# Attention row maxima: two of eight pairs of row groups per half taken from folded differences

## The chip, the cores and the metric

The kernel runs on the eight cores of one Trainium2 chip. Four cores work on one batch row each time: through the first three layers each of the four does the whole row, and in the last layer each does its own part of the tokens. No core sends anything to another. The metric is the device time of the slowest core in microseconds; smaller is better. A core has a TensorE (PE) for matrix products, a VectorE (DVE), a ScalarE (ACT), a GpSimd (POOL) and a SyncE (SP) that issues transfers. Products land in PSUM, eight banks of 128 x 512 f32; everything else lies in SBUF.

## The reference

Four conditioned layers follow each other on x (2 x 1024 x 256). Two of them, the second and the third, hold the attention that the change touches; it has 16 heads of 16 columns:

```python
# layer 1 (layer 2 is the same with quantized projections)
qkv = (h @ Wqkv + bqkv).reshape(B, L, 3, H, HD)
q, k, v = jnp.moveaxis(qkv, 2, 0)
attn = jnp.einsum('blhd,bmhd->bhlm', q, k) * HD ** (-0.5)
attn = jax.nn.softmax(attn, axis=-1)
out = jnp.einsum('bhlm,bmhd->blhd', attn, v).reshape(B, L, D)
```

The softmax needs the largest score of each query ahead of its exponentials. The first layer is a gated recurrence with a ternary MLP, and the last a single-head attention; both are left out here, as the change doesn't reach them.

## The kernel before

One core's attention over 1024 tokens is cut into eight **halves**: a half is 4 heads by 512 queries, `h = 0..7`. Two halves share a group of heads `i = h // 2`, whose queries and keys lie in one of three stacks (`q_st`, `k_st`; each a bf16 high part and its remainder, 48 rows per head, even heads on rows 0 to 47 and odd ones on rows 64 to 111, so that products of an even and an odd head use different halves of TensorE's rows).

Scores are computed twice. Once by rows (`row_scores`, L2680): 128 queries of one head by 512 of the 1024 keys, a **unit**, in one of the three banks of `RING`. VectorE reduces it to 128 maxima (`tile_max`, L2796). A half has 4 heads x 4 groups of 128 queries x 2 halves of the keys = 32 units. Two neighbouring columns of row groups, of an even and an odd head, are a **pair**; a half has eight pairs. The maxima are negated (L2807), transposed by TensorE (L2666), read by ScalarE (L2867) and sent by SyncE as a 49th row into `q_st`. Then the scores are computed again by keys (`key_scores`, L2710), with the maximum already subtracted, two heads at a time into banks 2 and 3 or 4 and 5. ScalarE takes exponentials of 128 x 1024 (`exps`, L2848), and TensorE multiplies them with the values (`values`, L2726, four heads side by side in columns). A **step** is 128 keys: two key products, two exponentials, two blocks of values; a half has eight steps. `read_outputs` (L2855), `turn_outputs` (L2735) and `normalize` (L2814, L2817) end a half.

Each engine runs its own program in order. What TensorE does in a step is written out in `STEP_ORDER`: keys, unit, keys, values of the step before, unit, unit, values, unit. The units of a step belong to the next half (`AHEAD_UNITS` is the lead). TensorE writes a unit's bank only when VectorE has read what stood there three items before, and the banks of a key product only when ScalarE has read them one step before.

The first half can't be hidden so. Its maxima are taken ahead of the first step in another way: for each of its eight pairs `spread` (L2695) puts the difference between the scores of the first 512 keys and of the last 512 into the key products' banks, as four products, the second two with negated keys (`minus_k`, made once by VectorE, L2822). ScalarE writes its Relu to `above` (L2878). A unit over the last 512 keys then gives the maximum of all 1024 by one fused add-and-max on VectorE (L2793): b + relu(a - b) = max(a, b). Between these units TensorE does products that nobody reads, which keep it in use (L2744).

GpSimd copies the values of the next group into `v_st` (L2642) and splits the later stages' weights (`later_weights`); in layer 1 ScalarE copies nine pieces of weights (L2872), one per step from the ninth step on.

Of the kernel before, what the change touches and what calls it, by code (L numbers as in the profile page):

```python
# [19 lines left out]
ALU = mybir.AluOpType  # L20
# [5 lines left out]
P = 128  # L26
# [2396 lines left out]
STEP_UNITS = UNITS // TB  # L2423
STEP_ORDER = (("keys", 0), "tile", ("keys", 1), ("values", 0), "tile", "tile", ("values", 1), "tile")
# [4 lines left out]
FIRST_PAIRS = FIRST_UNITS // 2  # L2429
LOWEST = -3.0e38  # L2430

WARM_ROWS, WARM_FIRST, WARM_UNIT, WARM_TURN, WARM_END = 20, 10, 1, 3, 10
AHEAD_UNITS = 14
TURN_BEHIND = 4

FIRST_FILLS = ("pair",) * 2 + ("unit",) + ("unit", "unit", "pair") * (FIRST_PAIRS - 2) + ("unit",) * 3
# [60 lines left out]
def attention(nc, m, S, io, layer):  # L2497
# [25 lines left out]
    above = a.f32(FIRST_PAIRS, 2, HALF)  # L2523
# [7 lines left out]
    units = FIRST_UNITS + (NH - 1) * UNITS  # L2531

# [3 lines left out]
    def unit_at(u):  # L2536

        if u < FIRST_UNITS:
            return 0, first_col(*divmod(u, 2)), 1
        h, n = divmod(u - FIRST_UNITS, UNITS)  # L2540
        two, half, odd = n // 4, n // 2 % 2, n % 2
        return h + 1, (2 * (two // TQ) + odd) * TQ + two % TQ, half

    def last_of(h):
        return FIRST_UNITS + h * UNITS
# [4 lines left out]
    done, last_turn = 0, steps  # L2550
    for step in fills:
        upto = min(FIRST_UNITS + STEP_UNITS * (step + 1) + AHEAD_UNITS, units)
        if step == last_turn:
            fills[step].append(("turn", NH - 1))
        for u in range(done, upto):
            fills[step].append(("unit", u))
            h, n = divmod(u - FIRST_UNITS, UNITS)
            if u >= FIRST_UNITS and n + 1 == (TURN_BEHIND if h else 2):
                fills[step].append(("turn", h))
            if u == units - 1:  # L2560
                last_turn = step + 1
# [6 lines left out]
    def fills_of(step):  # L2568
        return list(fills[step])

# [19 lines left out]
    def ring_bank(x):  # L2590
        return RING[slot_of[x] % len(RING)] * BANK

# [3 lines left out]
    with nc.Block() as block:  # L2596
# [27 lines left out]
        def _(pool):  # L2624
# [5 lines left out]
            for i in range(NG):  # L2630
                if i == 2:
                    add_output_bias(pool, m, layer)
# [13 lines left out]
                ins.then_inc(v_copied.sem, 1)  # L2646

        @block.tensor
        def _(pe):
            def fill(x):  # L2650
# [1203 lines left out]
```

## Time and profile before

| | us |
|---|---|
| median of 2 runs (928.33 to 930.62) | 929.48 |
| profiled execution, its own time | 931.48 |
| its span, slowest core (core 4; the others 921.0 to 928.8) | 929.9 |
| attention of layer 1, first fused maximum to last exponential | 292.6 to 477.1 |
| attention of layer 2, the same | 597.1 to 780.1 |
| eight steps of a settled half | 20.9 to 21.3 |

The two attention stages take some 368 of the 930 us. Within them the work repeats every half, so one half, once read closely, stands for most of the time. Numbers of busy time come from one profiled execution. Matrix products are pipelined and their ends are modelled, so a busy TensorE isn't necessarily a full one: the starts of successive instructions tell more.

### The profile page before, as it was taken

How to read it: one execution, taken by the hardware profiler on the slowest of the kernel's cores; microseconds unless marked ns; L12 is line 12 of the kernel's file. 1: busy time of each engine (PE TensorE's matmuls, PEld its weight loads, DVE VectorE, ACT ScalarE, POOL GpSimd, SP SyncE). 2: the span in 40 equal slices, each digit the busy share in tenths (PEclk: the TensorE clock that was granted, in tenths of full speed). 3: DMA queues.
4: the chain of work that ended last, by engine and by line, in shares of the span. 5: the costliest groups of instructions: out<-in, count | busy, mean ns of one | idle time of the engine just before them, and what ended most of it. 6: DMA issues, size and time to landing. Idle time of an engine off the chain costs nothing. (4 is left out here: it accounts for less than half of the span.)

```text
span 929.9 us, 16557 instructions; the slowest of 8 cores (921.0 to 929.9 us)
## 1 busy us (share of the span) xinstructions
PE 676.8 (73%) x5133; PEld 337.3 (36%) x5148; DVE 657.8 (71%) x1373; ACT 537.5 (58%) x674; POOL 256.6 (28%) x246
## 2 busy tenths in 40 slices
PE   1234574244768999999975895899999998465775
PEld 0112333122534333333343384533333334244464
DVE  3676756786775899999517467689999952787523
ACT  5877863136834388777861633447777786264332
POOL 1121326435644004000002743400540000354343
PEclk9997777557978799999996997889999999778898
DMA  8994000030034101000002103310100000211000
GB/s 263 334 319 165 0 1 1 0 124 24 1 104 108 35 2 35 2 2 2 2 2 72 75 2 108 114 36 2 36 1 2 2 2 2 68 79 41 1 1 12
DMA packets 18468, 50.77 MB, mean 55 GB/s; under 512 B 3904, under 2 KB 10957, under 8 KB 15950
## 3 DMA queue, kind: packets, MB, share of 16 engines
q1 hardware_dynamic: 18376, 49.70, 16.7%
q8 instruction: 45, 0.74, 0.3%
q14 instruction: 39, 0.32, 0.1%
q10 hardware_dynamic: 8, 0.00, 0.0%
HBM read 45.16 MB, written 4.47 MB: 53 GB/s over the span
## 5 line engine op out<-in xcount | busy, mean ns | idle before, releaser
L2848 ACT ACTIVATE arena<-ps 128x1024 f32<-128x1024 f32 x256 | 247.6, 1022 | 78.9 <-PE ps L2710 78.6
L2796 DVE TENSOR_REDUCE arena<-ps 128x1 f32<-128x512 f32 x448 | 276.2, 683 | 16.1 <-PE ps L2680 13.8
L2726 PE MATMUL ps<-arena 128*32 128x256 f32 x2048 | 160.7, 394 | 3.5 <-ACT arena L2848 1.4
L2680 PE MATMUL ps<-arena 48*128 48x512 bf16 x480 | 155.3, 396 | 3.1 <-DVE arena L2793 1.7
L2710 PE MATMUL ps<-arena 49*128 49x512 bf16 x512 | 116.4, 386 | 4.7 <-ACT arena L2848 4.2
L2680 PEld LDWEIGHTS ps<-arena 48*128 48x128 bf16 x480 | 41.1, 94 | 130.8 <-issue 127.7
L2010 POOL TENSOR_TENSOR arena<-arena,neghalf 128x4 f32<-128x4 f32 (+1 forms) x12 | 16.9, 1406 | 244.1 <-DVE arena L1973 110.7
L2144 PE MATMUL ps<-arena,w 128*128 128x512 bf16 (+1 forms) x236 | 58.7, 409 | 19.9 <-DVE arena L2136 18.2
L2726 PEld LDWEIGHTS ps<-arena 128*32 128x32 f32 x2048 | 43.6, 108 | 71.5 <-issue 66.1
L2642 POOL COPY arena<-arena 128x64 f32<-128x64 f32 x64 | 11.7, 239 | 166.2 <-PE ps L2726 166.0
L1399 PE MATMUL ps<-ident,arena 128*128 128x128 f32 x108 | 20.0, 343 | 48.0 <-DVE arena L1295 18.1
L1787 PE MATMUL ps<-ident,arena 128*128 128x128 f32 x160 | 25.3, 310 | 35.8 <-PEq L1230 9.7
L2144 PE MATMUL ps<-w,arena 128*128 128x256 bf16 x380 | 45.4, 280 | 5.2 <-DVE arena L2283 1.5
L2144 PEld LDWEIGHTS ps<-arena,w 128*128 128x128 bf16 x244 | 26.7, 111 | 49.2 <-issue 33.9
L2144 PEld LDWEIGHTS ps<-w,arena 128*128 128x128 bf16 x380 | 38.0, 101 | 12.0 <-issue 6.4
L1813 PE MATMUL ps<-w,arena 128*128 128x512 bf16 x91 | 28.9, 461 | 16.2 <-DVE arena L1633 9.7
L2710 PEld LDWEIGHTS ps<-arena 49*128 49x128 bf16 x512 | 30.0, 94 | 28.6 <-issue 23.2
L2814 DVE RECIPROCAL arena<-ps 128x16 f32<-128x16 f32 x16 | 4.0, 251 | 49.7 <-PE ps L2735 49.7
L1787 PEld LDWEIGHTS ps<-ident,arena 128*128 128x128 f32 x160 | 20.9, 162 | 43.5 <-issue 43.4
L157 PE MATMUL ps<-ident 128*128 128x128 f32 x270 | 32.9, 277 | 4.7 <-PEq L2197 3.5
L1399 PEld LDWEIGHTS ps<-ident,arena 128*128 128x128 f32 x108 | 16.3, 179 | 51.5 <-issue 51.0
L2130 ACT ACT_TABLE_LOAD x6 | 7.7, 1283 | 46.1 <-PE ps L1399 43.3
(396 smaller groups left out, 1224.7 us busy)
## 6 DMA issues: line engine op xcount, KB each, us to landing
arena<-in_ada_w SPq DMA_DIRECT2D x6, 1536.0 KB, 21.4
arena<-in_w SPq DMA_DIRECT2D x7, 1024.0 KB, 11.7
arena<-qk SPq DMA_DIRECT2D x72, 64.0 KB, 2.2
qk<-arena SPq DMA_DIRECT2D x16, 256.0 KB, 2.5
arena<-in_cond_w SPq DMA_DIRECT2D x1, 3584.0 KB, 12.5
arena<-in_w SPq DMA_DIRECT2D x3, 768.0 KB, 8.6
arena<-in_w SPq DMA_DIRECT2D x1, 2048.0 KB, 25.2
arena<-in_ada_w SPq DMA_DIRECT2D x1, 1792.0 KB, 9.5
```

What stands on the lines that cost most here:

```text
L157: nc.tensor.transpose(m.ps[:, bank * BANK:bank * BANK + P], m.ident[:, :], m.ident[:, :])
L1399: mm = nc.tensor.transpose(m.ps[:, bank + t * P:bank + (t + 1) * P], src[:, t, k * P:(k + 1) * P], m.ident[:, :])
L1787: mm = nc.tensor.transpose(m.ps[:, bank + t * P:bank + (t + 1) * P], src[:, t, :], m.ident[:, :])
L1813: mm = nc.tensor.matmul(m.ps[:, base + j * BANK:base + (j + 1) * BANK], ints[:, c % 2, k, t * P:(t + 1) * P], w_up[:, k, cols], start=(k = ...
L2010: pool.tensor_tensor(rstd[:, c % 2, 0:n], ve[:, c % 2, 0:n], m.neghalf[:, 0:n], ALU.pow).then_inc(rstd_ready.sem, 1)
L2144: mm = nc.tensor.matmul(out, lhs, rhs, start=(j == 0), stop=(j == n - 1))
L2642: ins = pool.tensor_copy(v_st[:, i % 2, t, :, 0:HD], v[:, b * TB + t, hg * HG * HD:(hg + 1) * HG * HD].rearrange("p (j d) -> p j d", j=HG))
L2680: return nc.tensor.matmul(m.ps[:, bank:bank + BANK], q_st[rows, s, j // 2, q * P:(q + 1) * P], k_st[rows, s, j // 2, half * BANK:(half + 1 ...
L2710: mm = nc.tensor.matmul(m.ps[:, bank:bank + BANK], k_st[rows, s, r, t * P:(t + 1) * P], q_st[rows, s, r, q * HALF:(q + 1) * HALF], start=T ...
L2726: mm = nc.tensor.matmul(m.ps[32 * j:32 * j + 32, PV_BANK + cols.start:PV_BANK + cols.stop], v_st[:, h // 2 % 2, t, j, :], prob[:, step % S ...
L2796: nc.vector.tensor_reduce(maxes[:, h % 2, col, half:half + 1], m.ps[:, bank:bank + BANK], AX.X, ALU.max).then_inc(maxed.sem, 1)
L2848: nc.scalar.activation(prob[:, step % SLOTS, 2 * r:2 * r + 2, :].rearrange("p j n -> p (j n)"), m.ps[:, (2 + 2 * r) * BANK:(4 + 2 * r) * B ...
```

## The change

Two pairs of each later half, the fourth and the eighth (`FOLDED`), and the first four pairs of the second half (`AHEAD_PAIRS`) are taken in the way of the first half: four products of differences (`spread`), a Relu on ScalarE (`relu`), and two fused units on VectorE in place of four plain ones. The differences go into the key products' banks, which key products and pairs now use in turn (`score_slot`, `score_bank`). In each half a pair stands in the second and in the sixth step (`PAIR_STEPS`), between two units in the middle of the step; its units follow some steps later. The units per step are now 4, 5, 3, 2, 3, 5, 3, 3 (`STEP_UNITS`), 28 per half in place of 32, and 24 stand ahead of the first step in place of 30. GpSimd negates the keys of the later groups (`negative_keys`). Ahead of the first step TensorE does one unread product (`warm_rows`) behind each tile and eight at the end, into the outputs' bank.

```diff
-STEP_ORDER = (("keys", 0), "tile", ("keys", 1), ("values", 0), "tile", "tile", ("values", 1), "tile")
+STEP_ORDER = (("keys", 0), "tile", ("keys", 1), ("values", 0), "tile", "pair", "tile", ("values", 1), "tile")
...
+AHEAD_PAIRS = 4
+EARLY_PAIRS = ROW_PAIRS + AHEAD_PAIRS
+FOLDED = (3, 7)
+PAIR_STEPS = {1: (1, 7), 5: (2, 3)}
+STEP_UNITS = (4, 5, 3, 2, 3, 5, 3, 3)
...
-FIRST_FILLS = ("pair",) * 2 + ("unit",) + ("unit", "unit", "pair") * (FIRST_PAIRS - 2) + ("unit",) * 3
+FIRST_FILLS = ("pair",) * 2 + ("tile",) + ("tile", "tile", "pair") * (EARLY_PAIRS - 2) + ("tile",) * 4
...
+    def score_bank(x):
+        return (2 + 2 * (score_slot[x] % 2)) * BANK
...
+    def negative_keys(eng, i):
+        whole = HALF_ROWS + SHIFT
+        return eng.tensor_scalar(minus_k[0:whole, :, :], k_st[0:whole, i % STACKS, :, HALF:L], -1.0, None, ALU.mult)
...
+                if i:
+                    if i == 1:
+                        add_output_bias(pool, m, layer)
+                    pool.wait_ge(*stack_in[i % STACKS].upto(loaded(i % STACKS, i // STACKS + 1)))
+                    pool.wait_ge(*pair_mm.upto(pair_of[2 * i - 1, FOLDED[-1]] + 1))
+                    negative_keys(pool, i).then_inc(negated.sem, 1)
...
+            def wait_scores_read(x):
+
+                if score_slot[x] >= 2:
+                    what, j = scores[score_slot[x] - 2]
+                    pe.wait_ge(*{"pair": pair_read, "keys": exped}[what].upto(j + 1))
...
+            def warm_rows(n):
+
+                for _ in range(n):
+                    nc.tensor.matmul(m.ps[:, PV_BANK:PV_BANK + HALF], q_st[0:SHIFT, 0, 0, 0:P], k_st[0:SHIFT, 0, 0, 0:HALF],
+                                     start=True, stop=True)
...
+                    elif what == "pair":
+                        if pair_in(step) is not None:
+                            spread(("pair", pair_in(step)))
...
-                if h == 0:
-                    dve.wait_ge(*pair_read.upto(u // 2 + 1))
-                    more = above[:, u // 2, u % 2, :]
+                if folded:
+                    n, odd = folded
+                    dve.wait_ge(*pair_read.upto(n + 1))
+                    more = above[:, n % ROW_PAIRS, odd, :]
...
+            def relu(n):
+                x = ("pair", n)
+                act.wait_ge(*pair_mm.upto(n + 1))
+                if n >= ROW_PAIRS:
+                    act.wait_ge(*maxed.upto(folded_pairs[n - ROW_PAIRS][2]))
+                bank = score_bank(x)
+                nc.scalar.activation(above[:, n % ROW_PAIRS, :, :].rearrange("p j n -> p (j n)"), m.ps[:, bank:bank + L],
+                                     ACT.Relu).then_inc(pair_read.sem, 1)
...
-            for pair in range(FIRST_PAIRS):
...
+            for n in range(EARLY_PAIRS - 2):
+                relu(n)
             act.wait_ge(*qk_out1.upto(0))
-            for x in early:
-                if x[0] == "turn":
-                    read_maxima(x[1])
+            read_maxima(0)
+            for n in range(EARLY_PAIRS - 2, EARLY_PAIRS):
+                relu(n)
             for step in range(steps):
                 exps(step)
+                if pair_in(step) is not None:
+                    relu(pair_in(step))
```

TensorE, one step of the first half. L2710 is a key product, L2680 a unit, L2726 a product with the values. Before:

```order
L2710 MATMUL ps<-arena 128x512 [waits exped]
L2710 MATMUL ps<-arena 128x512
L2680 MATMUL ps<-arena 128x512 [waits maxed]
L2710 MATMUL ps<-arena 128x512 [waits exped]
L2710 MATMUL ps<-arena 128x512
L2726 MATMUL ps<-arena 32x256 [waits exped]
L2726 MATMUL ps<-arena 32x256 x3
L2680 MATMUL ps<-arena 128x512 [waits maxed] x2
L2726 MATMUL ps<-arena 32x256 x4
L2680 MATMUL ps<-arena 128x512 [waits maxed]
```

After, the second step of the first half, from its second key product on (L2748 is a key product, L2709 a unit, L2733 a product of a pair, L2764 one with the values):

```order
L2748 MATMUL ps<-arena 128x512 [waits exped]
L2748 MATMUL ps<-arena 128x512
L2764 MATMUL ps<-arena 32x256 [waits v_copied,exped]
L2764 MATMUL ps<-arena 32x256 x3
L2709 MATMUL ps<-arena 128x512 [waits maxed]
L2733 MATMUL ps<-arena 128x512 [waits exped]
L2733 MATMUL ps<-arena 128x512
L2733 MATMUL ps<-arena 128x512 [waits negated]
L2733 MATMUL ps<-arena 128x512
L2709 MATMUL ps<-arena 128x512 [waits maxed]
L2764 MATMUL ps<-arena 32x256 x4
L2709 MATMUL ps<-arena 128x512 [waits maxed] x2
```

The pair's four products stand between the two middle units, behind a wait for an exponential, and the step has five units.

ScalarE, two steps of layer 1's second half. L2848 is an exponential, L2872 a copy of weights. Before:

```order
L2848 ACTIVATE arena<-ps 128x1024 [waits st_mm,pv_mm]
L2848 ACTIVATE arena<-ps 128x1024 [waits st_mm]
L2872 ACTIVATE w<-arena 128x512 [waits next_in_up]
L2848 ACTIVATE arena<-ps 128x1024 [waits st_mm,pv_mm]
L2848 ACTIVATE arena<-ps 128x1024 [waits st_mm]
L2872 ACTIVATE w<-arena 128x512 [waits next_in_up]
```

After (L2894 is an exponential, L2884 a Relu, L2918 a copy of weights):

```order
L2894 ACTIVATE arena<-ps 128x1024 [waits st_mm,pv_mm]
L2894 ACTIVATE arena<-ps 128x1024 [waits st_mm]
L2884 ACTIVATE arena<-ps 128x1024 [waits pair_mm,maxed]
L2918 ACTIVATE w<-arena 128x512 [waits next_in_up]
L2894 ACTIVATE arena<-ps 128x1024 [waits st_mm,pv_mm]
L2894 ACTIVATE arena<-ps 128x1024 [waits st_mm]
L2918 ACTIVATE w<-arena 128x512 [waits next_in_up]
```

The Relu stands between the step's exponentials and the copy, ahead of the next step's exponentials.

TensorE, around the transposes of the first maxima, ahead of the first step. L2680 is a unit, L2744 an unread product, L2663 a transpose. Before:

```order
L2680 MATMUL ps<-arena 128x512 [waits maxed]
L2744 MATMUL ps<-arena 128x512 [waits pair_read]
L2744 MATMUL ps<-arena 128x512
L2744 MATMUL ps<-arena 128x512 [waits pair_read]
L2744 MATMUL ps<-arena 128x512 x5
L2663 MATMUL ps<-ident,arena 4x128 [waits maxed,neg_ready]
L2663 MATMUL ps<-ident,arena 4x128 x3
L2744 MATMUL ps<-arena 128x512 [waits pair_read]
```

After (L2709 is a unit, L2779 an unread product, L2694 a transpose, L2733 a product of a pair):

```order
L2709 MATMUL ps<-arena 128x512 [waits maxed]
L2779 MATMUL ps<-arena 128x512
L2694 MATMUL ps<-ident,arena 4x128 [waits maxed,neg_ready]
L2694 MATMUL ps<-ident,arena 4x128 x3
L2779 MATMUL ps<-arena 128x512
L2733 MATMUL ps<-arena 128x512 [waits pair_read]
L2733 MATMUL ps<-arena 128x512
L2733 MATMUL ps<-arena 128x512 [waits negated]
L2733 MATMUL ps<-arena 128x512
L2709 MATMUL ps<-arena 128x512 [waits maxed]
```

One unread product stands behind each tile now, and two more pairs follow the transposes.

## Rows read from the trace of the kernel before

**Rows 1.** The page's table of engines: busy us, share of the span, instructions.

```profile
PE 676.8 (73%) x5133; PEld 337.3 (36%) x5148; DVE 657.8 (71%) x1373; ACT 537.5 (58%) x674; POOL 256.6 (28%) x246
```

**Rows 2.** Stretches: both starts, halves, and steps without units; columns in the first line.

```profile
core 4: us, PE busy (x) PEld busy (x) DVE busy (x) ACT busy (x) POOL busy (x), PEclk, DMA share, GB/s
292.60:313.40 20.80, 19.69 (x102) 7.73 (x102) 18.14 (x46) 7.45 (x9) 8.20 (x20) 0.75 0.26 69
319.00:325.00 6.00, 6.00 (x47) 1.21 (x44) 4.16 (x7) 3.61 (x4) 0.00 (x0) 0.62 0.01 3
...
313.40:336.00 22.60, 22.14 (x180) 6.45 (x177) 19.92 (x35) 15.62 (x18) 0.00 (x0) 0.85 0.02 6
336.00:357.10 21.10, 20.84 (x199) 6.96 (x197) 20.32 (x37) 20.04 (x27) 0.00 (x0) 1.00 0.04 11
...
378.20:399.40 21.20, 20.81 (x200) 7.01 (x197) 20.33 (x37) 16.16 (x19) 0.00 (x0) 1.00 0.01 2
...
456.70:475.20 18.50, 16.00 (x186) 6.28 (x184) 0.68 (x2) 17.52 (x20) 0.00 (x0) 1.00 0.01 2
...
617.70:638.90 21.20, 20.74 (x180) 6.40 (x177) 19.75 (x35) 15.61 (x18) 0.00 (x0) 0.92 0.03 10
```

**Rows 3.** Instructions by line and shape: count, busy us, mean ns, idle before.

```profile
L2796 DVE TENSOR_REDUCE arena<-ps 128x1 f32<-128x512 f32 x448 | 276.2, 683 | 16.1 <-PE ps L2680 13.8
L2848 ACT ACTIVATE arena<-ps 128x1024 f32<-128x1024 f32 x256 | 247.6, 1022 | 78.9 <-PE ps L2710 78.6
...
L2793 DVE CUSTOM_DVE_ANT_0 arena<-ps,arena 128x512 f32<-128x512 f32 x32 | 20.4, 688 | 5.4 <-PE ps L2680 2.9 <-ACT arena L2878 2.0
```

**Rows 4.** VectorE in order of time: start, us, instruction, count.

```profile
414.88 7.42 DVE L2796 TENSOR_REDUCE arena<-ps 128x1 f32<-128x512 f32 x12 [0.34 <-PE ps L2680]
...
598.34 0.69 DVE L2793 CUSTOM_DVE_ANT_0 arena<-ps,arena 128x512 f32<-128x512 f32 x1
...
598.95 0.69 DVE L2793 CUSTOM_DVE_ANT_0 arena<-ps,arena 128x512 f32<-128x512 f32 x1
```

**Rows 5.** TensorE in order of time, a step that nothing held back.

```profile
406.57 0.63 PE L2735 MATMUL ps<-ident,arena 128*128 128x128 f32 x4
407.13 0.39 PE L2710 MATMUL ps<-arena 49*128 49x512 bf16 x2
...
407.88 0.64 PE L2726 MATMUL ps<-arena 128*32 128x256 f32 x8
408.45 0.39 PE L2680 MATMUL ps<-arena 48*128 48x512 bf16 x2
408.77 0.64 PE L2726 MATMUL ps<-arena 128*32 128x256 f32 x8
409.34 0.39 PE L2680 MATMUL ps<-arena 48*128 48x512 bf16 x1
```

**Rows 6.** ScalarE and TensorE in order of time, idle time and its end in brackets.

```profile
407.67 1.94 ACT L2848 ACTIVATE arena<-ps 128x1024 f32<-128x1024 f32 x2 [1.39 <-PE ps L2710]
...
456.69 3.77 ACT L2848 ACTIVATE arena<-ps 128x1024 f32<-128x1024 f32 x4 [0.21 <-PE ps L2710]
...
460.78 1.94 ACT L2848 ACTIVATE arena<-ps 128x1024 f32<-128x1024 f32 x2 [0.33 <-PE ps L2710]
...
462.87 0.39 PE L2710 MATMUL ps<-arena 49*128 49x512 bf16 x2 [0.52 <-ACT arena L2848]
```

**Rows 7.** GpSimd in layer 2's attention, in order of time.

```profile
666.38 1.89 POOL L2158 TENSOR_SCALAR arena<-arena 128x2048 f32<-128x2048 f32 x1 [0.15 <-POOL w L2159]
668.43 7.09 POOL L2159 TENSOR_SCALAR w<-arena 128x2048 bf16<-128x2048 f32 x1 [0.15 <-POOL arena L2158]
```

**Rows 8.** ScalarE's second, third and fourth pair of exponentials in layer 1.

```profile
315.55 1.94 ACT L2848 ACTIVATE arena<-ps 128x1024 f32<-128x1024 f32 x2 [0.23 <-PE ps L2710]
319.31 1.94 ACT L2848 ACTIVATE arena<-ps 128x1024 f32<-128x1024 f32 x2 [1.82 <-PE ps L2710]
323.32 1.94 ACT L2848 ACTIVATE arena<-ps 128x1024 f32<-128x1024 f32 x2 [2.08 <-PE ps L2710]
```

More of the change, by code:

```diff
@@ L2529, in attention @@
     steps = NH * TB
-    units = FIRST_UNITS + (NH - 1) * UNITS
     def first_col(pair, odd):
         return (2 * (pair // TQ) + odd) * TQ + pair % TQ
[L2536 to L2545, printed above, removed]
+    row_units, last_of, folded_pairs = [], [], []
+    for h in range(NH):
+        for pair in range(ROW_PAIRS):
+            folded = h == 0 or pair in FOLDED or (h == 1 and pair < AHEAD_PAIRS)
+            for half in (1,) if folded else (0, 1):
+                row_units += [(h, first_col(pair, odd), half, (len(folded_pairs), odd) if folded else None) for odd in range(2)]
+            if folded:
+                folded_pairs.append((h, pair, len(row_units)))
+        last_of.append(len(row_units))
+    units, n_pairs = len(row_units), len(folded_pairs)
+    pair_of = {(h, pair): n for n, (h, pair, _) in enumerate(folded_pairs)}
     fills = {step: [] for step in range(-1, steps)}
     done, last_turn = 0, steps
+    upto = 2 * EARLY_PAIRS
     for step in fills:
-        upto = min(FIRST_UNITS + STEP_UNITS * (step + 1) + AHEAD_UNITS, units)
+        if step >= 0:
+            upto = min(upto + STEP_UNITS[step % TB], units)
         if step == last_turn:
@@ L2569, in fills_of, with pair_in @@
         return list(fills[step])
+    def pair_in(step):
+        ahead, pair = PAIR_STEPS.get(step % TB, (NH, 0))
+        return pair_of.get((step // TB + ahead, pair))
+    scores = [("pair", n) for n in range(EARLY_PAIRS)]
+    for step in range(steps):
+        scores += [("keys", 2 * step), ("keys", 2 * step + 1)]
+        if pair_in(step) is not None:
+            scores.append(("pair", pair_in(step)))
+    score_slot = {x: n for n, x in enumerate(scores)}
+    def score_bank(x):
+        return (2 + 2 * (score_slot[x] % 2)) * BANK
     ring = [x for step in range(-1, steps) for x in fills_of(step)] + [("out", NH - 1)]
@@ L2750, in _ @@
                 if what == "pair":
-                    spread(pair)
+                    spread(("pair", pair))
                     pair += 1
```

95 lines of the change are left out of this document (41 added, 54 removed).

## The prediction

> **What bounds the kernel now.** I read the page's table of engines first, then the stretches of one half of attention side by side, then the single instructions. Over the whole span no engine is full: VectorE is busy for 71% of it [rows 1]. Only the two attention stages are touched, so what counts is their stretches. In a settled half (eight steps, 21.2, 21.1 us in the rows shown, 20.9 to 21.3 in all) VectorE is busy for 20.2 to 20.3 us and ScalarE for 16.2 [rows 2]. VectorE's work there is 32 maxima (TENSOR_REDUCE, 128x512). Alone one takes 683 ns [rows 3], but in a row they start every 0.61 us: twelve took 7.42 us, so (7.42 - 0.68) / 11 = 0.61 [rows 4]. That gives 32 x 0.61 = 19.5 us; the other 0.8 are the negation of the maxima and the two instructions that scale the outputs. A half is thus VectorE's work plus some 0.8 us in which it waits. The first half of the second layer lasts 21.2 as well; that of the first layer 22.6, at a granted clock of 0.85 [rows 2]. After the last maxima, ScalarE alone sets the pace: nine steps of two exponentials and one reading of outputs took 18.5 us [rows 2], so (18.5 - 0.5) / 9 = 2.0 us per step.
>
> **VectorE.** A folded pair needs two fused add-and-max instructions in place of four maxima. The fused one takes 688 ns [rows 3], and in a row they start every 0.61 us too (598.34, 598.95) [rows 4]. Two pairs per half take away 4 x 0.61 = 2.4 us: 20.3 becomes 17.9.
>
> **ScalarE.** It gains two Relus of 128x1024, which are as wide as the exponentials: 1022 ns alone [rows 3], and (3.77 - 1.02) / 3 = 0.92 where four ran in a row [rows 6]; I take 0.95. Busy time goes from 16.2 to 18.1. With the hand-over that the pace of 2.0 per two reads contains, the half needs (18 x 1.0) + 0.5 for the outputs + 0.2 for the maxima = 18.7. The Trainium skill ("ScalarE: Activation LUTs", Rules for kernel authors) would have relu and max on VectorE and not on ScalarE. By it the fold is no gain, and the time stays near 929; the rows speak against that, as VectorE is the fuller engine here, and rival C takes up what would make the rule right.
>
> **TensorE.** This is the engine that the page hides, since its busy time (20.8 of 21.2 [rows 2]) counts waiting inside a pipelined matmul. I take it from a stretch in which nothing held it back, from 407.13 to 409.34 [rows 5]: the two key products with a unit between them until the values start, 0.75; each block of values 0.57; two units between the blocks 0.32; the second block 0.57. That is 2.21 us for a step with four units, and the transposes of the outputs add 0.56 (406.57 to 407.13). Per half, TensorE needs 8 x 2.21 + 0.56 + about 0.2 for the maxima = 18.4 now, which VectorE hides.
> The change gives the eight steps 4, 5, 3, 2, 3, 5, 3, 3 units and the two with five units a pair as well. The four products of a pair stand between the units u, u in the middle of the step. Six products in place of two, on alternating halves of the rows, should take what five take in the key stretch, 0.75 for 0.32: +0.43. The fifth unit is +0.2, a missing one -0.1 (estimates from the 0.32 for two). The steps are then 2.2, 2.85, 2.65 (with the outputs), 2.0, 2.3 (with the maxima), 2.85, 2.1, 2.1: together 19.05. So TensorE becomes the fullest engine, ahead of ScalarE's 18.7 and VectorE's 17.9.
>
> **A half after.** The engines' floors are 19.05 at best. Step by step the latest engine is: 2.5 (ScalarE, reading outputs), 3.06 (VectorE, five units), 2.65, 2.0, 2.3, 3.06, 2.1, 2.1, together 19.8. On top comes a new wait: the pair may only be written when the first exponential of the step has been read. That exponential starts 0.54 us after its product (407.13 [rows 5] to 407.67 [rows 6]) and takes 1.02; some 0.2 later TensorE may go on (the last exponential ended at 462.72, the product started at 462.87 [rows 6]), so at 1.75, and TensorE arrives at about 0.64 + 0.57 + 0.16 = 1.4. Queued behind that wait on TensorE stand a unit, the second block of values, two units and the next key products, for which ScalarE waits. It lengthens a pair step from 3.06 to about 3.2. I take 20.0 us per half, so -1.05. The bounds are 18.7 (everything overlaps, as deep as ScalarE's pace allows) and 21.1 (nothing gained).
>
> **The second half of layer 1** is an exception: ScalarE also copies weights there and is busy for 20.0 of 21.1 us [rows 2]. Two Relus make it 21.9, and with 0.4 to 1.1 of hand-over it lasts 22.5: +1.4 (0.8 to 2.0).
>
> **The start.** From the first fused maximum to the first exponential 20.8 us pass, with VectorE busy for 18.1 [rows 2]. Four early pairs take the place of eight tiles by two fused units each, so 24 units stand there and not 30: up to 6 x 0.61 = 3.7 us less. Against it, two Relus are now queued on ScalarE behind the reading of the first maxima and the transfer it issues, the key products wait for these Relus, and TensorE gets a single warming product behind each of 25 tiles and eight more at the end. The granted clock over this stretch is 0.75 [rows 2], so partly 1.2 and partly 2.4 GHz; eight products of 0.2 to 0.4 us are 1.7 to 3.4 us on the path. I take -1.0 per attention, with -3.7 and +2 as bounds.
>
> **GpSimd** takes over the negation of the keys for three later groups, 112x1024 in bf16. No row shows that operation on it. Its TENSOR_SCALAR of 2048 columns took 1.89 us in one form and 7.09 in another [rows 7], so 0.9 to 3.6 us for 1024. It is queued behind the copies of the values and must be done between the second and the sixth step of a half, over 9 us; I take nothing on the path. In front of the later weights it delays these by the same 0.9 to 3.6 us plus a step; they are used after attention.
>
> **The sum.** Units are spread over 52 of 64 steps as before, so 6.5 halves per layer, less the exception: 12 halves x -1.05 = -12.6; the exception +1.4; two starts -2.0. Together -13.2. The profiled execution took 931.5 us (span 929.9), 2 us above the median 929.5; from it the sum gives 918.3, from the median **916**.
>
> **Rivals.**
> A. As summed: TensorE and the pair's wait set the halves at 19.4 to 20.6, and the time is 909 to 923. Chance 0.42.
> B. TensorE hides the pairs. Units run ahead in three banks, so VectorE's long and short steps even out, and halves last 18.7 to 19.2: 12 x -2.1 + 1.0 - 3.0 = -27, 902 us. For it: VectorE and ScalarE both fall below 19. Against it: TensorE's 19.05. Chance 0.24.
> C. ScalarE has no room where it matters. It waits 1.39 us for key products in one step of each half [rows 6] and about half a microsecond in the others; if these gaps stay where they are and the Relu comes on top, six steps stay at 2.45 and two last 3.2 to 3.4, which is 21.1 and more: 929 us. Against it: the gaps exist because VectorE holds TensorE up, and that load falls. Chance 0.14.
> D. Slower. The four products of a pair don't run two at a time, as each row half adds onto its own bank twice: 4 x 0.21 and a restart, 0.95 for the pair, behind the wait at 1.75. A pair step is then 1.75 + 0.95 + 0.2 + 0.57 + 0.4 = 3.9 us. With the six others at 13.7, two at 3.9 give 21.5, and at the rate of waits seen before (21.1 over 20.3) up to 22.3. The point from which the change loses is (21.1 - 13.7) / 2 = 3.7 per pair step. At +1.0 per half: 12 + 1.4 + 0 = 943 us, and 950 if the starts lose 2 to 3 us each as well. Chance 0.10.
> E. The clock at the start. After the first products the second and third steps took 3.76 and 4.01 us where 2.2 to 2.4 is usual [rows 8]; the granted clock was 0.62 from 319 to 325 [rows 2], so mostly 1.2 GHz, after a stretch in which TensorE waited for VectorE. If the warming products keep it at 2.4 GHz, layer 1 gains 1.8 + 2.0 beyond A, and layer 2, whose first half ran at 0.92 [rows 2], about half of that: 911 us. The Trainium skill ("TensorE: Matmul & The Clock Gate", Part 1) has the clock throttled by default and released by activity, which points to E; the fall here came while TensorE was in use but half idle, which agrees. Chance 0.10.
>
> **How the numbers follow.** About 2% (18.6 us) is what a measurement of this kernel can tell from no change; faster by it means under 910.9. That holds B (0.23), some of A (0.06) and of E (0.04): 0.33. Slower means over 948: the worse part of D, 0.05. The rest, 0.62, lies within 2%. Low end of the range: 901, which leaves out the third of B that ends near 18.7 per half (0.08). High end: 931, C with the starts no faster; D lies above it (0.10).
>
> **What would show it.** Right: in the profile after, a settled half of 20 us, VectorE at about 18 of it and no longer the one that is waited for, ScalarE at 18, pair steps of 3.1 to 3.3 us against 2.1 to 2.6 for the others, and a second half of layer 1 that is longer than the third. Halves under 19.3 would show B, halves of 21 with ScalarE idle as before C, pair steps over 3.7 D, no slow steps behind the first exponentials E. The forecast is wrong above all if six products between the values cost TensorE clearly more or less than 0.75 us.

## The result and the profile after

The changed kernel takes 943.99 us (median of 11 executions) against 930.81 for the kernel before, run beside it: a ratio of 1.0136 with an interval of 1.0106 to 1.0166. The forecast was 916, with 931 as its high end. The profiled execution took 933.95 us (span 931.7, cores 924.3 to 931.7), the quickest of all; what makes others some 10 us longer is looked at in the second half of this text. Ratios and means over executions leave out those in a slower state, in which a kernel is some per cent longer at a lower granted clock; medians hold them.

Engines of the slowest core, as in [rows 1], then groups as in [rows 3] with GpSimd's negation:

```profile
PE 683.3 (73%) x5198; PEld 335.2 (36%) x5198; DVE 626.2 (67%) x1375; ACT 573.2 (62%) x708; POOL 273.9 (29%) x252
```

```profile
L2894 ACT ACTIVATE arena<-ps 128x1024 f32<-128x1024 f32 x256 | 247.5, 1023 | 49.3 <-PE ps L2748 48.5
L2831 DVE TENSOR_REDUCE arena<-ps 128x1 f32<-128x512 f32 x312 | 199.9, 686 | 33.3 <-PE ps L2709 30.6 <-issue 0.3
L2828 DVE CUSTOM_DVE_ANT_0 arena<-ps,arena 128x512 f32<-128x512 f32 x100 | 65.2, 688 | 18.4 <-PE ps L2709 14.0 <-ACT arena L2884 4.0 <-issue 0.2
...
L2618 POOL TENSOR_SCALAR arena<-arena 112x1024 bf16<-112x1024 bf16 x6 | 16.6, 2774 | 36.9 <-PE ps L2733 36.9
```

VectorE lost 31.6 us of busy time. Its 68 fewer units at the forecast's 0.61 would have been 41; but they stand in a row less often, and one that stands alone counts with 0.69. It waits longer ahead of its maxima: 33.3 + 18.4 where it was 16.1 + 5.4 [rows 3], most of it for TensorE.

Stretches of core 1, columns as in [rows 2]: start, first and second half of layer 1, two settled halves.

```profile
291.10:312.00 20.90, 19.00 (x110) 7.98 (x106) 15.36 (x49) 12.61 (x14) 9.34 (x20) 0.88 0.31 82
312.00:335.10 23.10, 23.00 (x182) 6.29 (x180) 17.76 (x32) 17.84 (x20) 2.79 (x1) 0.81 0.01 1
335.10:357.50 22.40, 21.70 (x204) 6.95 (x201) 18.80 (x36) 21.76 (x29) 0.00 (x0) 1.00 0.03 9
379.40:401.25 21.85, 21.78 (x208) 6.98 (x209) 19.00 (x36) 18.30 (x21) 0.00 (x0) 1.00 0.01 2
401.25:422.68 21.43, 21.22 (x201) 6.80 (x201) 18.34 (x36) 18.19 (x21) 4.24 (x9) 1.00 0.01 2
```

VectorE (18.3) and ScalarE (18.2) are about as busy as forecast (17.9 and 18.1), yet the last of these halves lasts 21.4 and not 20.0, at full clock. TensorE in the second and third step of that half, in order of time as in [rows 5], then VectorE:

```profile
403.93 0.64 PE L2764 MATMUL ps<-arena 128*32 128x256 f32 x8 [0.20 <-ACT arena L2901]
404.50 0.39 PE L2709 MATMUL ps<-arena 48*128 48x512 bf16 x1
404.74 0.61 PE L2733 MATMUL ps<-arena 48*128 48x512 bf16 x4
405.17 0.37 PE L2709 MATMUL ps<-arena 48*128 48x512 bf16 x1
405.47 0.64 PE L2764 MATMUL ps<-arena 128*32 128x256 f32 x8
...
407.01 0.64 PE L2764 MATMUL ps<-arena 128*32 128x256 f32 x8
407.59 0.76 PE L2709 MATMUL ps<-arena 48*128 48x512 bf16 x2
408.28 0.64 PE L2764 MATMUL ps<-arena 128*32 128x256 f32 x8
```

```profile
404.99 1.35 DVE L2831 TENSOR_REDUCE arena<-ps 128x1 f32<-128x512 f32 x2 [0.27 <-PE ps L2709]
406.54 3.08 DVE L2831 TENSOR_REDUCE arena<-ps 128x1 f32<-128x512 f32 x5 [0.20 <-PE ps L2709]
```

In the pair step the middle block lasts 0.97 (404.50 to 405.47: unit 0.24, four products 0.43, unit 0.30), not 0.75. VectorE waits 0.27 and 0.20 meanwhile and then has five units in a row. In the next step two units take 0.69 (407.59 to 408.28) where 0.32 is usual: the second seems to wait for a bank that VectorE has not read, which narrow_max below puts to the test. The eight steps of the fifth half of layer 2, by the first exponentials (core 0):

| step | 1 | 2 (pair) | 3 (outputs) | 4 | 5 | 6 (pair) | 7 | 8 | sum |
|---|---|---|---|---|---|---|---|---|---|
| forecast | 2.5 | 3.2 | 2.65 | 2.0 | 2.3 | 3.2 | 2.1 | 2.1 | 20.05 |
| before | 2.42 | 2.56 | 3.32 | 2.42 | 2.62 | 2.72 | 2.52 | 2.67 | 21.25 |
| after | 2.42 | 3.24 | 3.17 | 2.21 | 2.42 | 3.26 | 2.59 | 2.22 | 21.53 |

Of the 1.48 us that this half lasts beyond the forecast, 1.01 lie in the two steps behind the pairs and only 0.10 in the pair steps. The step with two units, the fourth, lasts 2.21 like a step with four [rows 5]. Core 1 shows why: the single unit between the blocks of values takes 0.32 (410.76 to 411.08), as two do.

```profile
410.19 0.64 PE L2764 MATMUL ps<-arena 128*32 128x256 f32 x8
410.76 0.39 PE L2709 MATMUL ps<-arena 48*128 48x512 bf16 x1
411.08 0.64 PE L2764 MATMUL ps<-arena 128*32 128x256 f32 x8
411.65 0.39 PE L2748 MATMUL ps<-arena 49*128 49x512 bf16 x2
```

The theories for the long half: V, VectorE's backlog behind a pair step holds TensorE; T, TensorE's own chain through the pair is too long; S, ScalarE has no room for the Relu.

### The profile page after: what moved, and what is told of

It reads as the page before. It is cut to its first block and busy times, and to the rows that moved or that the text cites. A ratio compares the mean times of both kernels' runs of the same rounds, so it can differ in the third digit from the quotient of the medians.

```text
span 931.7 us, 16759 instructions; the slowest of 8 cores (924.3 to 931.7 us)
## 1 busy us (share of the span) xinstructions
PE 679.9 (73%) x5183; PEld 336.2 (36%) x5198; DVE 627.6 (67%) x1375; ACT 573.2 (62%) x708; POOL 273.5 (29%) x252
## 5 line engine op out<-in xcount | busy, mean ns | idle before, releaser
L2894 ACT ACTIVATE arena<-ps 128x1024 f32<-128x1024 f32 x256 | 247.4, 1022 | 46.7 <-PE ps L2748 45.8
L2831 DVE TENSOR_REDUCE arena<-ps 128x1 f32<-128x512 f32 x312 | 199.7, 685 | 30.6 <-PE ps L2709 27.8
L2764 PE MATMUL ps<-arena 128*32 128x256 f32 x2048 | 160.0, 393 | 2.6 <-ACT arena L2894 1.5
L2709 PE MATMUL ps<-arena 48*128 48x512 bf16 x412 | 134.5, 389 | 2.8 <-DVE arena L2828 2.4
L2748 PE MATMUL ps<-arena 49*128 49x512 bf16 x512 | 108.7, 387 | 4.7 <-ACT arena L2894 3.7
L2828 DVE CUSTOM_DVE_ANT_0 arena<-ps,arena 128x512 f32<-128x512 f32 x100 | 65.2, 688 | 18.8 <-PE ps L2709 17.2
L2144 PE MATMUL ps<-arena,w 128*128 128x512 bf16 (+1 forms) x236 | 58.6, 409 | 20.4 <-DVE arena L2136 18.2
L2764 PEld LDWEIGHTS ps<-arena 128*32 128x32 f32 x2048 | 43.8, 108 | 74.7 <-issue 70.4
L2709 PEld LDWEIGHTS ps<-arena 48*128 48x128 bf16 x412 | 32.9, 94 | 95.9 <-issue 91.4
L2884 ACT ACTIVATE arena<-ps 128x1024 f32<-128x1024 f32 x50 | 50.7, 1023 | 11.7 <-PE ps L2733 8.9
L1399 PE MATMUL ps<-ident,arena 128*128 128x128 f32 x108 | 20.0, 343 | 47.2 <-DVE arena L1295 18.1
L2748 PEld LDWEIGHTS ps<-arena 49*128 49x128 bf16 x512 | 28.7, 94 | 53.5 <-issue 45.6
L2733 PE MATMUL ps<-arena 48*128 48x512 bf16 x200 | 38.0, 397 | 1.5 <-ACT arena L2894 1.3
## 6 DMA issues: line engine op xcount, KB each, us to landing
arena<-in_ada_w SPq DMA_DIRECT2D x6, 1536.0 KB, 21.1
```

The source lines that it names most:

```text
L2144: mm = nc.tensor.matmul(out, lhs, rhs, start=(j == 0), stop=(j == n - 1))
L2709: return nc.tensor.matmul(m.ps[:, bank:bank + BANK], q_st[rows, s, j // 2, q * P:(q + 1) * P], k_st[rows, s, j // 2, half * BANK:(half + 1 ...
L2733: mm = nc.tensor.matmul(m.ps[:, bank:bank + BANK], q_st[rows, s, j // 2, at:at + P], keys, start=(n == 0), stop=(n == 1))
L2748: mm = nc.tensor.matmul(m.ps[:, bank:bank + BANK], k_st[rows, s, r, t * P:(t + 1) * P], q_st[rows, s, r, q * HALF:(q + 1) * HALF], start=T ...
L2764: mm = nc.tensor.matmul(m.ps[32 * j:32 * j + 32, PV_BANK + cols.start:PV_BANK + cols.stop], v_st[:, h // 2 % 2, t, j, :], prob[:, step % S ...
L2828: nc.vector.tensor_tensor_reduce(more, m.ps[:, bank:bank + BANK], more, 1.0, LOWEST, ALU.add, ALU.max, accum_out=maxes[:, h % 2, col, 0:1] ...
```

## The experiments

Of each profiled execution, over 8 cores and two attentions: start (first Relu to first exponential), first half, and the third to sixth halves; mean, and smallest to largest.

| kernel | ratio to before, interval | start | first half | halves 3 to 6 |
|---|---|---|---|---|
| before | 1 | 21.7, 19.5-22.8 | 21.4, 19.9-23.8 | 21.07 |
| after | 1.0136, 1.0106-1.0166 | 19.5, 18.5-21.2 | 22.7, 20.3-24.4 | 21.64 |
| after_again | 1.0139, 1.0116-1.0163 | 20.1, 18.7-30.1 | 23.7, 20.3-31.3 | 21.64 |
| early_only | 1.0141, 1.0081-1.0201 | 23.6, 18.2-30.0 | 21.8, 19.9-23.5 | 21.22 |
| even | 1.0082, 1.0042-1.0121 | 22.4, 18.8-30.1 | 22.4, 21.6-23.5 | 21.16 |
| pair_late | 1.0250, 1.0207-1.0293 | 19.6, 18.6-21.2 | 25.1, 21.3-30.8 | 22.31 |
| no_unread | 1.0057, 1.0030-1.0083 | 17.8, 16.3-19.0 | 23.5, 22.3-31.3 | 21.64 |
| early_no_unread | 0.9997, 0.9969-1.0025 | 18.4, 17.4-19.2 | 22.1, 21.3-23.4 | 21.24 |
| even_no_unread | 0.9967, 0.9944-0.9991 | 18.4, 17.3-19.2 | 22.3, 21.7-23.9 | 21.15 |
| units_first | 0.9971, 0.9951-0.9992 | 18.0, 16.3-19.0 | 22.5, 21.6-24.3 | 21.15 |
| one_pair | 0.9966, 0.9934-0.9997 | 17.7, 16.3-19.0 | 22.4, 21.6-24.0 | 21.15 |
| before_unread | 0.9983, 0.9950-1.0016 | 21.2, 19.7-27.7 | 21.4, 19.9-23.9 | 21.05 |
| late_halves | 0.9979, 0.9946-1.0012 | 21.1, 18.0-21.8 | 21.4, 20.0-23.7 | 21.15 |
| unit_late | 1.0004, 0.9959-1.0048 | 19.2, 17.6-28.3 | 20.3, 20.0-22.5 | 21.15 |

**after_again.** No edit.

> The changed kernel, as it is, once more. Its profile put a settled half at 21.4 to 21.5 us where 20.0 was forecast, and its slowest core at 931.7, while its timed runs had slowest cores of 935 to 946 and quickest ones of 918 to 927 in the same execution. Theory P (place: the spread comes from stretches whose length differs from core to core, the starts and first halves, through the granted clock): settled halves 21.5 on every core again, first halves anywhere from 20 to 24.5, and the core that is latest has its loss there. Rival Q (the profiled execution was special): some settled halves above 22 on the latest core. Time 938 to 948 either way.

945.06 us. Settled halves are the same on every core, but for one to 0.01 us; there P held, not Q. On three of sixteen occasions a stretch is long, beyond P's 20 to 24.5: one start of 30.1 and two first halves of 29.4 and 31.3. Core 1's start and the first eight us of its half, then the same of core 5, columns as in [rows 2]:

```profile
591.10:599.10 8.00, 8.00 (x33) 2.86 (x30) 4.78 (x14) 3.99 (x4) 7.64 (x19) 0.50 0.43 100
599.10:621.20 22.10, 22.10 (x80) 7.53 (x77) 11.85 (x35) 8.79 (x10) 0.12 (x1) 0.50 0.14 37
621.20:629.20 8.00, 7.91 (x46) 1.85 (x44) 5.54 (x9) 5.70 (x6) 2.57 (x1) 0.57 0.01 2
```

```profile
586.80:594.80 8.00, 7.54 (x52) 3.49 (x49) 6.84 (x23) 6.54 (x7) 7.60 (x20) 1.00 0.48 113
594.80:605.90 11.10, 10.29 (x61) 4.30 (x58) 8.52 (x29) 6.11 (x7) 1.31 (x1) 0.91 0.21 54
605.90:613.90 8.00, 7.91 (x38) 1.74 (x36) 5.51 (x9) 5.51 (x6) 2.54 (x1) 0.50 0.11 30
```

The same instructions: 30.1 us at a granted clock of 0.50 (1.2 GHz), 19.1 near 1.00. TensorE is busy throughout in the slow one, VectorE for 16.6 of 30.1. Some 2 us ahead of its first product TensorE had stood idle for 4.55 us; that alone isn't the reason, as a start behind 3.84 us of idle time began at 1.00 (even, core 7) and one behind 1.51 at 0.50 (early_only, core 0). In the slow start one early pair takes 2.13 us from unread product to unread product (594.66 to 596.79). Two unread products, two of the pair and one unit use the even heads' rows in that time, one behind the other every 0.43:

```profile
594.66 0.63 PE L2779 MATMUL ps<-arena 48*128 48x512 bf16 x1
...
596.79 0.63 PE L2779 MATMUL ps<-arena 48*128 48x512 bf16 x1
```

**early_only.** The early pairs and unread products alone.

```diff
-FOLDED = (3, 7)
+FOLDED = ()
-STEP_UNITS = (4, 5, 3, 2, 3, 5, 3, 3)
+STEP_UNITS = (4,) * 8
```

> Only the four early pairs and the new warming products of the change; every later half has 32 plain units again, four per step, and GpSimd negates nothing. All theories: settled halves back at 21.1 (20.9 to 21.3), second half of layer 1 at 21.2. If the timed loss of the change (13 us) sits in the folded pairs of the later halves (12 halves by 0.4 and 1.4 for the second half of layer 1 give 6, plus a spread of unknown cause), the time is 925 to 929, below the kernel before, as the starts are 1 to 3 us shorter each. If it sits in the new warming and the start (first halves at 22 to 24 through the clock), the time is 934 to 940 though all settled halves are 21.1.

946.44 us, above both ranges of the expectation, with settled halves of 21.2: the start alone can lose what the change loses. Six of sixteen starts last 30.0. Its spans run from 916.4 to 950.6 us in one execution.

**even.**

```diff
-STEP_UNITS = (4, 5, 3, 2, 3, 5, 3, 3)
+STEP_UNITS = (4, 4, 3, 3, 3, 4, 4, 3)
```

> The changed kernel with 4, 4, 3, 3, 3, 4, 4, 3 units per step in place of 4, 5, 3, 2, 3, 5, 3, 3: the fifth unit of a pair step stands one step later. Theory V (VectorE gets its units late in a pair step, has a backlog of three banks at its end, and holds TensorE by 0.37 us in the middle of the next step): pair steps fall from 3.25 to 3.0 to 3.1, the step after may stay at 3.1 and 2.6 or gain 0.1, and a half lasts 20.9 to 21.2. Theory T (the six products between the two blocks of values and the wait for the exponential ahead of them are what is long, VectorE is not): the same number of products stands in a half, so 21.4 to 21.5. Theory S (ScalarE's Relu takes its whole length because the next key products wait for it): 21.5 too, with ScalarE idle before exponentials as after the change (46.7 us).

941.44 us. The step behind the first pair falls from 3.17 to 2.78, that behind the second from 2.59 to 2.39 (with a unit more), the pair steps, for which V had 3.0 to 3.1, stay at 3.23 and 3.26, and most halves last 21.0. V held for the steps behind, not for the pair steps. In the step behind, the two units take 0.31 (404.75 to 405.06):

```profile
404.17 0.64 PE L2764 MATMUL ps<-arena 128*32 128x256 f32 x8
404.75 0.39 PE L2709 MATMUL ps<-arena 48*128 48x512 bf16 x2
405.06 0.64 PE L2764 MATMUL ps<-arena 128*32 128x256 f32 x8
```

**pair_late.**

```diff
-... ("values", 0), "tile", "pair", "tile", ("values", 1), "tile")
+... ("values", 0), "tile", "tile", ("values", 1), "tile", "pair")
```

> The changed kernel with the four products of a pair at the end of their step, behind the second block of values, in place of between the two units in the middle. The wait for the step's first exponential is long over there, and the middle block is two units as in every step. Theory T (products and wait in the middle are what is long): the middle block falls from 0.97 and 1.14 us to 0.32, the end grows by 0.45, and a half gains 0.4 to 0.8: 20.7 to 21.1. Theory V (VectorE's backlog): units come more evenly, the hold of 0.37 in the next step goes as well, so 20.4 to 20.9. Theory S (ScalarE): the Relu starts later against its exponentials and the next key products wait longer for it, so 21.5 or more.

T and V missed: 952.53 us, pair steps mostly 3.6 to 3.7, halves 22.2 to 22.6. What S said of this run came: ScalarE stands idle for 0.85 us ahead of the Relu (the pair's products run from 406.09 to 406.90), and the next step's second key product then waits for the Relu:

```profile
407.06 1.02 ACT L2884 ACTIVATE arena<-ps 128x1024 f32<-128x1024 f32 x1 [0.85 <-DVE arena L2831]
```

```profile
408.23 0.39 PE L2748 MATMUL ps<-arena 49*128 49x512 bf16 x2 [0.73 <-ACT arena L2884]
```

So the place in the middle is the better one for ScalarE.

**no_unread, early_no_unread, even_no_unread.** The changed kernel, early_only and even, each with

```diff
-WARM_UNIT, WARM_LAST = 1, 8
+WARM_UNIT, WARM_LAST = 0, 0
```

> The changed kernel without any of the unread products ahead of the first step (the one behind each tile and the eight at the end). In the traces so far a start takes 18.5 to 21 us where its first eight us ran at a granted clock of 1.00, and 30 us where it ran at 0.50 throughout; in the kernel before, starts that began at 0.50 to 0.83 took 22 to 23. Theory K (at 1.2 GHz the unread products fill TensorE: per early pair four products, two units and two unread ones took 2.14 us against VectorE's 1.25): starts that begin at 0.50 now last 20 to 23 us, none 30, and the time falls to 930 to 937, with a smaller spread of the cores. Theory W (they are what keeps or brings back 2.4 GHz): more starts at 0.50 and first halves of 28 to 31 us on more cores, time 944 to 955.

> The four early pairs alone (later halves with 32 plain units), and without the unread products ahead of the first step. Under theory K starts of 18 to 22 us with first halves of 20 to 23.5 leave the settled halves of before, 21.1 to 21.4: 924 to 931, at or below the kernel before. Under theory W: 940 or more, as in the run with the early pairs alone and the unread products (946).

> The changed kernel with 4, 4, 3, 3, 3, 4, 4, 3 units per step and without the unread products. Settled halves 20.9 to 21.3 as measured with that order of units, second half of layer 1 at 21.9, third at 21.5. Under theory K 926 to 933, which is the kernel before within 0.5%; under theory W 940 or more.

937.56, 932.26 and 928.35 us. By the ratios they gain some 8, 13 and 11 us on the same kernels with the products, and no start is above 19.2. K held in its mechanism, though two of the three times lie just above its ranges and starts at 0.50 are shorter than its 20 to 23. W's times fall, but not all that it says of the clock: over the whole start the granted clock is 0.74, 0.61 and 0.61 in the mean of the cores, against 0.92 to 0.94 (the changed kernel), 0.77 (early_only) and 0.82 (even) with the products. The products do go with a higher clock in most starts; they cost more than it brings. One first half in no_unread still lasts 31.3, at 0.54, so such a half doesn't need the unread products. even_no_unread is below both kernels, 0.9967 with all of its interval under 1: some 3 us. Core 0 of even_no_unread, start and first eight us of the half:

```profile
294.80:302.80 8.00, 7.97 (x36) 3.16 (x32) 6.27 (x19) 5.95 (x6) 7.59 (x20) 0.50 0.53 106
302.80:313.90 11.10, 10.51 (x45) 3.44 (x41) 8.83 (x30) 6.72 (x9) 1.59 (x1) 0.50 0.09 25
313.90:321.90 8.00, 7.98 (x49) 1.84 (x46) 5.96 (x11) 5.54 (x6) 2.52 (x1) 0.56 0.32 67
```

It too runs at 0.50 throughout and lasts 19.1, not 30: the clock did not change, the work to be done at it did.

**narrow_relu.**

```diff
-... m.ps[:, bank:bank + L], ACT.Relu)
+... m.ps[:, bank:bank + n_cols], ACT.Relu)   # n_cols = L // 4 for steady pairs
```

> The changed kernel, but the Relus of the steady pairs read and write only the first 256 of 1024 columns (the maxima of the rest of those pairs are then not the reference's). ScalarE's work in a pair step falls from 2.96 us to about 2.2. Theory S (ScalarE's third read sets the pair step): pair steps fall from 3.25 to 2.5 to 2.8, and a half to 20.2 to 20.7. Theory T (TensorE's chain through the six products between the values sets it, 0.97 to 1.14 us for that block where 0.75 was forecast): pair steps stay at 3.1 to 3.25 and a half at 21.2 to 21.5. Theory V (VectorE's backlog) says nothing of the pair step, but the steps behind it stay at 3.1 to 3.2 and 2.5 to 2.6.

939.35 us in one execution. Pair steps 3.24 and 3.26, halves 21.42 to 21.94, as with the whole Relu. S falls for the place in the middle: ScalarE only waits longer, 0.93 in place of 0.29.

```profile
400.72 1.96 ACT L2894 ACTIVATE arena<-ps 128x1024 f32<-128x1024 f32 x2
402.67 0.38 ACT L2884 ACTIVATE arena<-ps 128x256 f32<-128x256 f32 x1
403.98 1.94 ACT L2894 ACTIVATE arena<-ps 128x1024 f32<-128x1024 f32 x2 [0.93 <-PE ps L2748]
```

**narrow_max.**

```diff
-... m.ps[:, bank:bank + BANK], AX.X, ALU.max)
+... m.ps[:, bank:bank + BANK // 2], AX.X, ALU.max)
```

> The changed kernel, unread products and all, but the plain maxima read only 256 of their 512 columns (the maxima are then not the reference's): VectorE's work on a plain unit falls from 0.61 to about 0.35 us. Theory V (VectorE's backlog at the end of a pair step holds TensorE by 0.37 us in the middle of the step behind): the steps behind the pairs fall from 3.17 to 2.8 and from 2.59 to 2.2, pair steps stay at 3.2, a half lasts 20.6 to 20.9. Rival (they are long for TensorE's own work): 21.4 as before.

The steps behind the pairs are 2.80 and 2.22, and the other six are as before to 0.01; halves last 20.7 to 21.2 (936.43 us in the profiled execution, with a start of 30.0 on one core). The two units take 0.32 again (407.53 to 407.85). So 0.74 of a half's 1.5 us beyond the forecast is VectorE's backlog; the rest isn't.

```profile
406.96 0.64 PE L2764 MATMUL ps<-arena 128*32 128x256 f32 x8
407.53 0.39 PE L2709 MATMUL ps<-arena 48*128 48x512 bf16 x2
407.85 0.64 PE L2764 MATMUL ps<-arena 128*32 128x256 f32 x8
```

**units_first, one_pair.** Both from even_no_unread.

```diff
-... ("values", 0), "tile", "pair", "tile", ("values", 1), "tile")
+... ("values", 0), "tile", "tile", "pair", ("values", 1), "tile")
```

one_pair has besides FOLDED = (7,) and 4, 4, 3, 3, 4, 4, 4, 4 units.

> The kernel of the run before with 4, 4, 3, 3, 3, 4, 4, 3 units and without the unread products, but the four products of a pair stand behind both middle units in place of between them, still ahead of the second block of values. In the pair steps so far the middle block of TensorE lasts 0.97 us (unit 0.24, four products 0.43, unit 0.30) or 1.14 with a wait of 0.17 for the exponential, where two units in a row take 0.32. Theory T (TensorE's chain through the pair step sets its 3.25 us, and 0.23 of it comes from parting the two units): the block falls to 0.75, the wait goes, a pair step lasts 3.0 and a half 20.4 to 20.6; 13 halves by 0.45 are 6 us, so 921 to 925. Theory X (the pair's four products cost what they cost wherever they stand, or the Relu that comes 0.3 later makes the next key products wait, as with the pair at the end of the step): pair steps 3.2 or longer, a half 21.0 or more, 928 to 933.

> As the kernel with the pair behind both middle units, but only one pair per half is folded (the one of the second step), the other is taken by four plain units again: 4, 4, 3, 3, 4, 4, 4, 4 units per step, 30 per half. If what a fold gains comes from the step behind it that loses a unit (the step with the outputs, 3.3 in the kernel before and 2.8 with three units) the first fold gains more than the second: steps 2.4, 3.0, 2.8, 2.2, 2.6, 2.7, 2.5, 2.4 make 20.6, as with two folds or below, 921 to 926. If VectorE's total work decides, the half is longer by 1.2 us less what it waited, 21.0 to 21.3 and 928 to 932.

In units_first the block falls to 0.77 (399.12 to 399.89) and a pair step to 3.03, as T has it, but the steps behind rise from 2.78 to 2.98 and from 2.39 to 2.60, as a key product there now waits for the Relu. That is the wait that X named, and T's half of 20.4 to 20.6 and its 921 to 925 us missed: a half stays at 21.0 and the time at 927.63. one_pair: 2.42, 3.03, 2.98, 2.22, 2.85, 2.59, 2.51, 2.42, again 21.0, 927.66 us, where 20.6 was expected if the first fold gains the more and 928 to 932 if VectorE's work decides. Halves 3 to 6 with two folded pairs (units_first), one (one_pair) and none (early_no_unread) last 21.15, 21.15 and 21.24: the fold gains next to nothing.

```profile
399.12 0.39 PE L2709 MATMUL ps<-arena 48*128 48x512 bf16 x2
399.36 0.61 PE L2733 MATMUL ps<-arena 48*128 48x512 bf16 x4
399.89 0.64 PE L2764 MATMUL ps<-arena 128*32 128x256 f32 x8
...
401.28 0.39 PE L2748 MATMUL ps<-arena 49*128 49x512 bf16 x2 [0.21 <-ACT arena L2884]
```

**before_unread.** The kernel before with

```diff
                     if pair == FIRST_PAIRS:
                         warm_halves(WARM_UNIT)
+                    else:
+                        nc.tensor.matmul(m.ps[:, PV_BANK:PV_BANK + HALF], ...)
```

> The kernel before with one thing of the change alone: a single unread product of 48 rows behind each of the 13 units that stand ahead of its eighth pair (its own unread products behind the later ones stay; no early pairs, no folded pairs). Theory K (at 1.2 GHz such products fill TensorE, and the clock stays there while they run): starts that begin at a granted clock of 0.50 last 26 to 31 us where 22 to 23 was measured, those at 1.00 still 19.5 to 21, settled halves 21.1, and the time is 935 to 943. Rival (the long starts need the four early pairs too): no start above 24 us, 929 to 933.

931.00 us: the time missed its expectation, the starts did not. Three of sixteen began at 0.50 and last 27.4 to 27.7, where the one start of the kernel before that began so lasts 22.8; of the others twelve keep 1.00 and last 19.7. The products cut both ways, and here the shorter starts pay for the long ones.

**late_halves, unit_late.** From even, behind the last four units

```diff
-                    warm_rows(WARM_UNIT)
+                    if pair == EARLY_PAIRS:
+                        warm_halves(2)
+                    else:
+                        warm_rows(WARM_UNIT)
```

and no eight at the end; in late_halves WARM_UNIT is 0, in unit_late 1.

> The kernel with 4, 4, 3, 3, 3, 4, 4, 3 units and no unread product behind the tiles, but two pairs of unread products, one on each half of the rows, behind each of the last four units ahead of the first step, into the key products' banks, as the kernel before has them behind its last fourteen. Without any, the first halves ran at a granted clock of 0.50 to 0.60 in their first eight us and lasted 21.7 to 23.9 us, the starts 17.3 to 19.2. Theory H (such products at the end bring TensorE to 2.4 GHz ahead of the first step): starts of 18 to 22 us, first halves of 20 to 21.5 on most cores, 923 to 928. Theory N (the first half begins at 1.2 GHz anyway): first halves of 22 to 24 as without them and starts longer by up to 3 us, 930 to 935.

> As the run beside it, with the change's single unread product behind each tile ahead of the last four units as well. The kernel before with single products added had starts of 19.7 us at 1.00 on 13 of 16 and of 27.4 to 27.7 on three that began at 0.50. If what begins at 0.50 stays there under them (theory K), starts are 18.5 to 20 us or 29 to 31, nothing between, and the cores of one execution lie 15 us apart or more where some are long: 932 to 940. If the products on both halves at the end are what was missing (theory H), long starts end at 25 to 28 and first halves are 20 to 21.5: 926 to 933.

late_halves: 928.99 us; seven of sixteen first halves last 20.0, H's number, but the starts 18.0 to 21.8: nothing is won by it. unit_late (934.15 us): fourteen of sixteen first halves last 20.0, at 0.98 to 1.00 in their first eight us, and fifteen starts 17.6 to 19.9; the sixteenth lasts 28.3 at 0.50, as K has it. So H holds for the first halves here and not for the long start. The first eight us of core 2's second first half, columns as in [rows 2]; over all cores the mean granted clock of these eight us is 0.94, in even 0.53:

```profile
606.10:614.10 8.00, 7.39 (x69) 2.25 (x66) 7.38 (x14) 7.29 (x8) 2.78 (x1) 1.00 0.20 59
```

Over its timed executions the mean of the eight cores is 920.3 us, the lowest of all and 3.3 below the kernel before (923.6), while the slowest core is at 930.0, no better than before (930.0).

## Why the prediction was wrong

**VectorE, ScalarE, the second half of layer 1, GpSimd**: near the forecast. 18.3 and 18.2 us busy for 17.9 and 18.1; 22.4 us, +1.3 over 21.1, for 22.5; 2.77 us for the negation, within 0.9 to 3.6, and no product waits for it. The Trainium skill ("ScalarE: Activation LUTs", Rules for kernel authors) would not have put relu and maximum on ScalarE. The fold is indeed hardly a gain (21.15 against 21.24 us per half), but narrow_relu shows that the time of the Relu isn't the reason.

**A half after**: this step failed, 20.0 forecast, 21.4 to 21.9 measured. The pair steps were right (3.25 for 3.2), though by another sum: the block costs 0.97 and not 0.75, as the pair parts two units that otherwise run in 0.32. What was taken for nothing was the hand-over to the step behind. The forecast took the latest engine of each step by itself; in fact the units a pair step hands over late are VectorE's work in the next, and with three banks it holds TensorE there (0.37 each, 0.74 of the 1.5 per half: narrow_max). And a missing unit, priced at -0.1, shortens nothing in the step with two: 2.21 where 2.0 was forecast, as one unit between the blocks takes TensorE's 0.32 as well.

None of the rivals is what happened. C's 21.1 per half came near in size, but its reason, that the Relu comes on top of ScalarE's gaps, doesn't fit narrow_relu, where a Relu of 0.38 left the pair step at 3.24. D has both the measured 943 us and, with 21.5, the measured half, by luck: its two pair steps of 3.9 are 3.25, and its other six steps of 13.7 are 15.0.

**The start**: forecast -1.0 with +2 as the bound, counting the eight products at the end and none of the 25 behind the tiles. At 1.2 GHz each of these takes 0.43 us on TensorE, which then is the bound of the whole start: 30 us, against 18.6 to 19.2 at 0.50 without them (even_no_unread). Where the clock was high, starts did get shorter, 18.5 to 21.2, more than forecast in the mean (19.5 against 21.7). That is in part the clock, 0.94 over the starts where it was 0.78: starts at 1.00 throughout went only from 19.5 to 18.8 and 19.1. The Trainium skill ("TensorE: Matmul & The Clock Gate", Part 1) has activity release the throttle; in after_again's slow start TensorE is shown busy for 22.10 of 22.10 us at 0.50 to the end, so the measurement goes against it there.

**The first half**: the sum counts it like the others, at -1.05, and rival E even hoped for a higher clock. The clock went the other way: in the first eight us of the first half it was 0.80 in the mean before, 0.61 after and 0.58 in after_again, and the first half went from 21.4 to 22.7 and 23.7. The change also takes out unread products on both halves of the rows that the kernel before has behind its last units (L2744). With two pairs of them back behind the last four units (unit_late) the first eight us run at 0.94 and the first half lasts 20.3, where it was 22.4 in even.

**The metric**: the forecast followed one core. Eight cores have sixteen such starts and first halves, and the slowest core counts. Beside after_again the mean of the cores went from 924.3 to 931.8 us, +7.5; the slowest went from 930.3 to 941.9, as its distance to the mean rose from 6.0 to 10.1. The terms of the sum, in us, measured in the profiles of after_again and before as means of the cores (the last from the timed executions):

| term | forecast | measured |
|---|---|---|
| two starts | -2.0 | -3.2 |
| two first halves | -2.1 | +4.7 |
| second half of layer 1 | +1.4 | +1.4 |
| the other halves up to the seventh | -10.5 | +4.7 |
| the slowest core's distance to the mean | 0 | +4.1 |

Open remains why a start begins at 1.2 GHz on one core and not on the next, and why first halves above 27 us came only in kernels with 4, 5, 3, 2, 3, 5, 3, 3 units.

## What to carry to other kernels

Work that is moved off the fullest engine gains only what the next engine in order can use: add up each step with the work that the step before hands over late, not step by step. Price a product that nobody reads at the lower clock too, and ask whether its engine has room for it there. Where the slowest of many cores is the time, a stretch that is long on some cores alone can cost much: in early_only, where six starts of sixteen were long in the profile, the mean of the cores rose by 3.2 us and the slowest by 14.3.

## What the runs showed of the hardware

A start that begins at a granted clock of 0.50 with TensorE full can stay there: 30 us, against 18.5 to 21.2 for the same instructions at 0.88 to 1.00. GpSimd's TENSOR_SCALAR of 112x1024 in bf16 takes 2.77 us, VectorE's of the same shape, for the first group, 0.43:

```profile
L2618 POOL TENSOR_SCALAR arena<-arena x6: 2767/2772/2786, 317.4 to 706.3; 112x1024 bf16<-112x1024 bf16 x6
L2618 DVE TENSOR_SCALAR arena<-arena x2: 427/427/427, 290.0 to 594.3; 112x1024 bf16<-112x1024 bf16 x2
```

The columns are count, smallest, median and largest time in ns, first and last start.
